# Audio tower on one core: rows and shared-expert results scattered to stores sorted by expert, a dense shared stage, plain tile loads

## The chip, the cores and the metric

The kernel runs on one core of one Trainium2 chip. The time is device microseconds (us) of one execution; lower is better. PE is the matrix engine (PEld its weight load), DVE the vector engine, ACT the scalar engine, POOL the GpSimd engine, SP the engine that here only starts transfers.

## The reference

Everything is fp32. The input is 64 sequences of 375 frames of 128 channels; 374 frames are used.

1. A token mixer: `z0 = tanh(|c0| x x)`; four times `x = tanh(x W_in + b_in)`, `z = tanh((|c| x x) W_out + b_out)`; the mean of the five z, averaged over pairs of frames, gives 187 tokens for each sequence.
2. `h = h + attention(layernorm(h))` with 8 heads; the scores are `xn Q_h xn^T` with a full 128x128 matrix for each head.
3. `h = h + ffn(layernorm(h))`. A gate picks one of 8 experts for each token (its weight is 1):

```python
h = silu(xf @ w1[e].T) * (xf @ w3[e].T)          # 128 -> 512, twice
y = h @ w2[e].T                                  # 512 -> 128
y = y + gelu(xf @ sw1.T) @ sw2.T                 # a shared expert, for every token
```

There are 64 x 187 = 11968 tokens.

## The kernel before

Phase 1 takes the sequences two at a time (32 pairs, 384 columns of which 374 are tokens). `iterations` runs a software pipeline over steps `it`, each with 12 places `n` (0 to 11): in step `it`, PE does the mixer of pair `it+2`, the queries of `it+1`, the scores of `it`, the end of the attention of `it-1` and the gate and ranks of `it-2`. Each engine has this order written out by hand and waits on semaphores. Steps 32 and 33 hold only what is left of the last pairs: softmax, weighted sum, layernorm, gate, rank. The order in each place is the order of the `if` lines.

For each pair, DVE makes the rows `[layernorm(h) | h]` (L645, L775), SP stores them to `row_store` in five transfers (L323), DVE chooses the expert and works out each token's place in that expert's list (`place_rows`, L697 to L709), and POOL scatters the token numbers to `lists` with three indirect transfers (L459), one per 128 rows.

After the last pair DVE builds a table of 101 tiles (L800 to L823): tile t has up to 128 tokens of one expert, `tab_row[t]` says where its list lies and `tab_w[t]` which weights it takes. 

Phase 2 runs over the 101 tiles (`tiles`: 8 unrolled, a loop of 8 to a turn, the rest unrolled). For each tile SP loads 128 token numbers (L337) and the expert's two up-matrices, 256 KB each, into one of four slots (L344); POOL gathers the 128 rows by these numbers (L474); PE transposes them (`rows_T`, L1059); ACT copies them to SBUF (L566); PE multiplies by the up-matrices (`up`, eight matmuls of 128 columns, L1071), by the shared expert's first matrix (`up_shared`, four, L1080), and later by both second matrices (four each, L1092 and L1096) into one PSUM bank. ACT does the tanh of the silu (L573) and the gelu (L579); DVE does the two products (`hidden`, L833 and L838) and adds h (L846); POOL scatters the result to the output by the token numbers (L481). PE's order in `step2(t)` is: up(t+1), up_shared(t+1), rows_T(t+2), both down products of t. 

## Time and profile before

| | |
|---|---|
| median of 3 runs | 1633.92 us (1633.83 to 1635.95) |
| the profiled execution | 1635.0 us, span 1633.3 us |
| PE busy | 96% of the span |
| DVE, ACT, POOL busy | 60%, 53%, 55% |
| mean granted clock of PE | 0.985 of full speed |

The span runs from the first to the last instruction; the profiled execution's own time is 1.7 us longer, and the median of the runs 1.1 us shorter than that time. A matmul of fp32 shows as two instructions. Their ends are modelled, so the distance between starts says what one costs.

### The profile page before, as it was taken

What the parts mean: (1) busy time and instruction counts of PE and PEld (TensorE: products, weight loads), DVE (VectorE), ACT (ScalarE), POOL (GpSimd) and SP (SyncE); (2) the same over time, 40 slices, a digit from 0 to 9 for tenths busy, and PEclk for the clock granted to TensorE, in tenths of its full rate; (3) what the DMA queues carried; (4) which work ended last, traced back from release to release, by engine and by line L of the source; (5) the groups of instructions that cost most, each with busy time, mean ns of one, the idle gap of its engine ahead of it and who ended that gap; (6) DMA issues with size and microseconds to landing.
All of it is one profiled execution on the core that took longest, in us unless ns stands there. A gap on an engine that the chain in (4) does not pass through costs nothing.

```text
span 1633.3 us, 40824 instructions
## 1 busy us (share of the span) xinstructions
PE 1567.6 (96%) x12077; PEld 1340.0 (82%) x12078; DVE 985.5 (60%) x2782; ACT 857.8 (53%) x2002; POOL 895.4 (55%) x1086
## 2 busy tenths in 40 slices
PE   6999999999999999999999999994699999999997
PEld 2787887877878778887788878883699999999997
DVE  2567777777777777777777777786233333333332
ACT  4566666666666666666666666642223322233331
POOL 6555666656666566665666656633244444444442
PEclk9999999999999999999999999997799999999999
DMA  3001000010010000001000010000455555555541
GB/s 131 11 20 30 20 21 25 23 28 19 19 26 22 28 19 19 25 23 28 19 19 24 23 28 20 11 21 20 138 158 160 159 159 157 157 155 157 156 149 50
DMA packets 75191, 101.21 MB, mean 62 GB/s; under 512 B 27365, under 2 KB 39786, under 8 KB 75008
## 3 DMA queue, kind: packets, MB, share of 16 engines
q1 hardware_dynamic: 63408, 81.78, 17.0%
q0 software_dynamic: 11152, 18.46, 3.7%
q8 instruction: 31, 0.51, 0.2%
q14 instruction: 24, 0.20, 0.1%
q10 hardware_dynamic: 576, 0.27, 0.1%
HBM read 82.24 MB, written 19.68 MB: 62 GB/s over the span
## 4 chain that ended last, share of the span: by engine, by line
PE 93%; DVE 2%; DMA 1%; POOL 1%; issue 1%; ACT 0%; SPq 0%; POOLq 0%; DVEq 0%; ACTq 0%
PE side_ps L869 21%; PE score_ps L930 14%; PE side_ps L899 7%; PE bank L1071 6%; PE score_ps L1071 6%; PE bank L1092 6%; PE bank L1080 6%; PE bank L1096 6%; PE bank L949 5%; PE side_ps L901 3%; PE bank L962 3%; PE bank L950 2%; PE bank L966 2%; PE bank L874 2%; PE side_ps L874 1%; PE side_ps L909 1%
## 5 line engine op out<-in xcount | busy, mean ns | idle before, releaser
L406 POOL TENSOR_TENSOR sq<-xl 128x374 f32<-128x374 f32 x256 | 206.4, 810 | 231.4 <-ACT xl L508 228.2
L543 ACT ACTIVATE prob<-score_ps,neg_max 128x187 f32<-128x187 f32 x756 | 272.5, 414 | 65.5 <-DVE neg_max L734 62.9
L930 PE MATMUL score_ps<-xnT,qx 128*128 128x187 f32 x1512 | 304.5, 324 | 0.0
L734 DVE TENSOR_REDUCE neg_max<-score_ps 128x2 f32<-128x374 f32 x378 | 206.5, 546 | 156.6 <-PE score_ps L930 149.3
L930 PEld LDWEIGHTS score_ps<-xnT,qx 128*128 128x128 f32 x1512 | 245.9, 190 | 38.6 <-issue 0.6
L474 POOL DMA_INDIRECT z<-row_store,tile_ids x101 | 103.6, 1026 | 232.8 <-DVE h_raw L846 215.3
L869 PE MATMUL side_ps<-sq,w_out_c 128*128 128x374 f32 x496 | 206.2, 497 | 5.9 <-POOL sq L406 5.1
L446 POOL TENSOR_TENSOR z_sum<-z_sum,z 128x374 f32<-128x374 f32 x192 | 185.4, 979 | 42.4 <-ACT z L508 41.3
L662 DVE COPY qx<-side_ps 128x384 f32<-128x384 f32 x256 | 142.5, 556 | 106.2 <-PE side_ps L901 95.9
L508 ACT ACTIVATE xl<-side_ps,b_in_sb 128x374 f32<-128x374 f32 x248 | 142.1, 573 | 118.6 <-PE side_ps L869 113.7
L508 ACT ACTIVATE z<-side_ps,b_out_sb 128x374 f32<-128x374 f32 x248 | 142.5, 574 | 96.4 <-PE side_ps L869 93.0
L573 ACT ACTIVATE sq<-bank 128x512 f32<-128x512 f32 x101 | 60.3, 597 | 203.8 <-PE bank L1071 203.8
L869 PE MATMUL side_ps<-xl,w_in_sb 128*128 128x374 f32 x372 | 157.9, 506 | 0.3
L899 PE MATMUL side_ps<-xnT,q_sb 128*128 128x256 f32 x512 | 155.5, 385 | 2.5 <-DVE qx L662 2.3
L833 DVE SCALAR_TENSOR_TENSOR sq<-sq,bank 128x512 f32<-128x512 f32 x101 | 69.5, 688 | 135.8 <-ACT sq L573 135.8
L949 PE MATMUL bank<-ident,prob 128*128 128x128 f32 x768 | 146.7, 273 | 0.8 <-ACT prob L543 0.8
L949 PEld LDWEIGHTS bank<-ident,prob 128*128 128x128 f32 x768 | 104.0, 141 | 39.1 <-issue 20.6
L459 POOL DMA_INDIRECT lists<-ids,place_i x96 | 98.1, 1022 | 59.3 <-issue 36.5
L481 POOL DMA_INDIRECT out_rows<-h_raw,tile_ids x101 | 102.8, 1018 | 44.1 <-issue 33.3
L846 DVE TENSOR_TENSOR h_raw<-z,bank 128x128 f32<-128x128 f32 x101 | 29.1, 288 | 158.0 <-PE bank L1096 158.0
L579 ACT ACTIVATE xl<-bank 128x512 f32<-128x512 f32 x101 | 60.3, 597 | 119.8 <-PE bank L1080 119.8
L899 PEld LDWEIGHTS side_ps<-xnT,q_sb 128*128 128x128 f32 x512 | 89.8, 190 | 37.9 <-DVE qx L662 5.3
(149 smaller groups left out, 3205.8 us busy)
## 6 DMA issues: line engine op xcount, KB each, us to landing
up_w<-in_w SPq DMA_DIRECT2D x202, 256.0 KB
xin<-in_xT SPq DMA_DIRECT2D x32, 374.0 KB, 3.0
row_store<-rows SPq DMA_DIRECT2D x64, 128.0 KB
w_sb<-in_w SPq DMA_DIRECT2D x1, 2048.0 KB, 9.7
row_store<-rows SPq DMA_DIRECT2D x32, 64.0 KB
row_store<-rows SPq DMA_DIRECT2D x32, 59.0 KB
tile_ids<-lists SPq DMA_DIRECT2D x101, 0.5 KB
z<-row_store,tile_ids POOLq DMA_INDIRECT x101, 2.8
```

The source lines that it names most:

```text
L406: gp.tensor_tensor(sq[i][:, h, :], xl[i][:, h, :], xl[i][:, h, :], ALU.mult).then_inc(s["squared"], 1)
L446: gp.tensor_tensor(z_sum[:, h, :], left[:, h, :], right[:, h, :], ALU.add)\
L474: gp.indirect_dma_start(got[n % BANKED][:, :], None, row_store, bass.IndirectOffsetOnAxis(ap=tile_ids[n % LISTED][:, :], axis=0), bounds_c ...
L508: act.activation(dst[:, h, :], mix_bank(a, u)[:, 0:FRAMES], ACT.Tanh, bias=bias[:, i:i + 1])\
L543: e = act.activation(prob[hp % 2][:, row, half * SECOND:half * SECOND + TOK], scores_in(c, n)[:, t, :], ACT.Exp, bias=neg_max[:, n % 4, t: ...
L662: dve.tensor_copy(qx[p][:, j // 2, :, HALF * (j % 2):HALF * (j % 2) + HALF], src).then_inc(s["qx_ok"], 1)
L734: dve.tensor_reduce(neg_max[:, n % 4, :], scores_in(c, n), AX.X, ALU.max, negate=True)\
L869: pe.matmul(mix_bank(a, u)[:, 0:FRAMES], w[:, i, :], rhs[:, h, :], start=True, stop=True)\
L899: pe.matmul(out[:, :, main:main + 128], q_sb[:, j, :], xnT[p][:, :].rearrange("p (t n) -> p t n", t=RT)[:, 0::2, :], start=True, stop=True)
L930: v = pe.matmul(out[:, t, :], q, xnT[p][:, half * SECOND:half * SECOND + TOK], start=True, stop=True)
L949: pe.transpose(dst[:, h, 0:128], p[:, h, first:first + 128], ident[:, :])
L1071: m = pe.matmul(up_ps[2 * i + n % 2][:, c * 128:c * 128 + 128], up_w[slot][:, i, c * 128:c * 128 + 128], xgT[n % 2][:, :], start=True, sto ...
```

## The change

- **Rows.** The two halves of a pair lie at columns 0 and 192 (before: 0 and 197). DVE writes the normalized rows into one of two buffers of 132 columns, POOL puts the token number into column 128, and the three indirect transfers of a pair scatter whole rows (528 bytes) to `sorted_rows`, at their place in the expert's region. SP stores h to `h2_store` and the transposed normalized rows to `xn2T_store`, one transfer each. The five row stores, the scatter of numbers and the gather are gone.
- **Shared expert.** It is computed for each pair on 384 columns: SP loads the pair's columns (`load_xs`), PE does four matmuls of 384 columns (`shared_up`), ACT four gelus, PE twelve matmuls of 128 columns (`shared_down`), DVE adds h, which SP has loaded (`load_base`), and POOL scatters the sum to `sorted_y` by the places kept in `place_all` (`scatter_y`, three indirect transfers). The first six up and five down parts stand in steps 32 and 33, the rest behind them. POOL also scatters 16 blocks of filling rows, for the ends of the regions.
- **Expert weights.** All of w1 and w3 (4 MB) is loaded once, during the dense stage, into SBUF that phase 1 used. For each tile ACT copies the expert's w1 block and DVE its w3 block to one of two slots (128x512 each).
- **Tiles.** SP reads a tile's rows and its base (h plus shared result) from the two stores with plain transfers, four tiles ahead; POOL casts column 128 to numbers and scatters the result. PE's order in `step2(t)` is up(t+1), rows_T(t+2), down(t); the down product alternates between two banks.

The core of the diff:

```diff
+SHARED_UP = ((PAIRS, 0), (PAIRS, 4), (PAIRS, 6), (PAIRS, 8), (PAIRS, 11), (PAIRS + 1, 2))
+SHARED_DOWN = ((PAIRS, 4), (PAIRS, 7), (PAIRS, 9), (PAIRS + 1, 1), (PAIRS + 1, 5))
+ADDED = ((PAIRS, 5), (PAIRS, 8), (PAIRS + 1, 0), (PAIRS + 1, 3))
+SENT = ((PAIRS, 9), (PAIRS, 11), (PAIRS + 1, 2), (PAIRS + 1, 5))
+SLOTS = 2
+XS = 4
+BASES = 4
+FIRST_ROWS = PAIRS - 6
...
+            def load_xs(k):
+                if k >= XS:
+                    sp.wait_ge(s["sh_mm"], (k - XS) * NC + NC)
+                sp.wait_ge(s["xn2T_stored"], (k + 1) * 16)
+                sp.dma_start(xs[k % XS], xn2T_store[k * 128:k * 128 + 128, :]).then_inc(xs_in[k % XS], 16)
+            def load_base(k):
+                if k >= BASES:
+                    sp.wait_ge(y_scattered[k % BASES], k // BASES * RT * 16)
+                sp.wait_ge(s["h2_stored"], (k + 1) * 16)
+                sp.dma_start(base[k % BASES], h2_store[k * COLS:(k + 1) * COLS, :].rearrange("(t p) x -> p t x", t=RT))\
+                  .then_inc(base_in[k % BASES], 16)
+            def load_rows(t, n):
+                place_t = sp.value_load(tab_row[0:1, bass.ds(t, 1)], min_val=0, max_val=E * REGION)
+                sp.dma_start(got[n % BANKED], sorted_rows[bass.ds(place_t * 128, 128), :]).then_inc(got_in[n % BANKED], 16)
+                return place_t
+            def load_y(place_t, n):
+                sp.dma_start(y_base[n % BANKED], sorted_y[bass.ds(place_t * 128, 128), :]).then_inc(y_in[n % BANKED], 16)
...
+                    wait(sp, s["h2_ok"], d * 2 + 2)
+                    sp.dma_start(h2_store[bass.ds(d * COLS, COLS), :].rearrange("(t p) x -> p t x", t=RT), h2[1 - par])\
+                      .then_inc(s["h2_stored"], 16)
+                    wait(sp, s["xn2T_ok"], d + 1)
+                    sp.dma_start(xn2T_store[bass.ds(d * 128, 128), :], xn2T[:, :]).then_inc(s["xn2T_stored"], 16)
...
+            for k in range(PAIRS):
+                if 2 <= k < PAIRS - XS:
+                    load_xs(k + XS)
+                if k < 2 * E:
+                    w_sb, w_up = (w1_sb, w1) if k % 2 == 0 else (w3_sb, w3)
+                    part = slice(k // 2 * INNER, k // 2 * INNER + INNER)
+                    sp.dma_start(w_sb[:, part], w_up[:, part]).then_inc(s["up_weights"], 16)
+                if 2 <= k < PAIRS - 2:
+                    load_base(k + 2)
+                if k == FIRST_ROWS:
+                    sp.wait_ge(s["dummy_rows"], 16)
+                    sp.wait_ge(s["dummy_y"], 16)
+                    for par in range(2):
+                        sp.wait_ge(scattered[par], 8 * PAIRS * RT)
+                    sp.wait_ge(s["padded"], 16 * E)
+                    sp.wait_ge(s["table_ok"], 4)
+                    first = [load_rows(t, t) for t in range(BANKED)]
+            for slot in y_scattered:
+                sp.wait_ge(slot, 16 * PAIRS // BASES * RT)
+            sp.wait_ge(s["y_padded"], 16 * E)
+            for t in range(BANKED):
+                load_y(first[t], t)
+            def more_rows(t, n, turn):
+                if has(t + BANKED):
+                    wait(sp, s["tile_ids_ok"], t + 1)
+                    load_y(load_rows(t + BANKED, n), n)
+            tiles(sp, more_rows)
...
+            def scatter_y(k):
+                gp.wait_ge(s["place_kept"], k + 1)
+                gp.wait_ge(s["base_ok"], k + 1)
+                for t in range(RT):
+                    gp.indirect_dma_start(sorted_y,
+                                          bass.IndirectOffsetOnAxis(ap=place_all[:, k * RT + t:k * RT + t + 1], axis=0),
+                                          base[k % BASES][:, t, :], None, bounds_check=E * CAP - 1,
+                                          oob_is_err=False).then_inc(y_scattered[k % BASES], 16)
...
+                wait_apart(gp, got_in[n % BANKED], (turn * (LISTED // BANKED) + n // BANKED + 1) * 16, s["filled"])
+                wait_apart(gp, stored[n % 2], (turn * (LISTED // 2) + n // 2) * 16, s["filled"])
                 wait_apart(gp, s["res_ok"], t + 1, s["filled"])
-                gp.indirect_dma_start(out, bass.IndirectOffsetOnAxis(ap=tile_ids[n][:, :], axis=0),
+                gp.tensor_copy(tile_ids[n % 2][:, :], got[n % BANKED][:, D:D + 1]).then_inc(s["tile_ids_ok"], 1)
+                wait_apart(gp, s["tile_ids_ok"], t + 1, s["filled"])
+                gp.indirect_dma_start(out, bass.IndirectOffsetOnAxis(ap=tile_ids[n % 2][:, :], axis=0),
                                       res[n % 2][:, :], None, bounds_check=ROWS - 1,
                                       oob_is_err=False).then_inc(stored[n % 2], 16)
...
+            for k in range(PAIRS):
+                if k >= 2:
+                    act.wait_ge(s["ysh_mm"], k - 1)
+                for c in range(NC):
+                    act.wait_ge(s["sh_mm"], k * NC + c + 1)
+                    act.activation(shared_of(k, c), sh_ps[c][:, 0:COLS], ACT.Gelu).then_inc(s["gelu_ok"], 1)
...
+            def up_copy(t, n):
+                if has(t):
+                    w = act.value_load(tab_w[0:1, bass.ds(t, 1)], min_val=0, max_val=(E - 1) * INNER)
+                    wait(act, s["up_mm"], (t - SLOTS) * 2 + 2)
+                    act.activation(up_w[n % SLOTS][:, 0, :], w1_sb[:, bass.ds(w, INNER)], ACT.Copy)\
+                       .then_inc(s["w1_ok"], 1)
...
+            def add_shared(k):
+                y = ysh_ps[k % 2]
+                dve.wait_ge(base_in[k % BASES], (k // BASES + 1) * 16)
+                dve.wait_ge(s["ysh_mm"], k + 1)
+                dve.tensor_tensor(base[k % BASES], base[k % BASES],
+                                  y[:, 0:COLS].rearrange("p (t n) -> p t n", t=RT), ALU.add).then_inc(s["base_ok"], 1)
...
+                    w = dve.value_load(tab_w[0:1, bass.ds(t, 1)], min_val=0, max_val=(E - 1) * INNER)
+                    wait(dve, s["up_mm"], (t - SLOTS) * 2 + 2)
+                    dve.tensor_copy(up_w[n % SLOTS][:, 1, :], w3_sb[:, bass.ds(w, INNER)]).then_inc(s["w3_ok"], 1)
...
+                up_copy(t + 2, n + 2)
                 hidden(t + 1, n + 1)
                 wait(dve, stored[n % 2], (turn * (LISTED // 2) + n // 2) * 16)
                 wait(dve, s["down_mm"], t + 1)
-                dve.tensor_tensor(res[n % 2][:, :], got[n % BANKED][:, D:2 * D], y_ps[:, 0:D], ALU.add)\
+                wait(dve, y_in[n % BANKED], (turn * (LISTED // BANKED) + n // BANKED + 1) * 16)
+                dve.tensor_tensor(res[n % 2][:, :], y_base[n % BANKED], y_ps[n % 2][:, 0:D], ALU.add)\
                    .then_inc(s["res_ok"], 1)
...
+            def shared_up(k):
+                if k == 0:
+                    pe.wait_ge(s["shared_weights"], 32)
+                    pe.wait_ge(s["exp_ok"], PAIRS * STEPS)
+                pe.wait_ge(xs_in[k % XS], (k // XS + 1) * 16)
+                for c in range(NC):
+                    if k > 0:
+                        pe.wait_ge(s["gelu_ok"], (k - 1) * NC + c + 1)
+                    pe.matmul(sh_ps[c][:, 0:COLS], sw1_sb[:, c * 128:c * 128 + 128], xs[k % XS],
+                              start=True, stop=True).then_inc(s["sh_mm"], 1)
+            def shared_down(k):
+                if k == 0:
+                    pe.wait_ge(s["pTA_ok"], PAIRS * 4)
+                    pe.wait_ge(s["pTB_ok"], PAIRS * 8)
+                elif k >= 2:
+                    pe.wait_ge(s["base_ok"], k - 1)
+                y = ysh_ps[k % 2]
+                for t in range(RT):
+                    for c in range(NC):
+                        if t == 0:
+                            pe.wait_ge(s["gelu_ok"], k * NC + c + 1)
+                        m = pe.matmul(y[:, t * 128:t * 128 + 128],
+                                      shared_of(k, c)[:, t * 128:t * 128 + 128],
+                                      sw2_sb[:, c * 128:c * 128 + 128], start=(c == 0), stop=(c == NC - 1))
+                m.then_inc(s["ysh_mm"], 1)
...
+            for k in range(len(SHARED_UP), PAIRS):
+                shared_up(k)
+                if k < PAIRS - 1:
+                    shared_down(k - 1)
...
             def step2(t, n, turn):
-                w = expert(t)
-                up(t + 1, n + 1, turn)
-                up_shared(t + 1, n + 1)
+                up(t + 1, n + 1)
+                w = pe.value_load(tab_w[0:1, bass.ds(t, 1)], min_val=0, max_val=(E - 1) * INNER)
                 rows_T(t + 2, n + 2, turn)
-                wait(pe, s["gelu_ok"], t + 1)
-                wait(pe, s["res_ok"], t)
-                for c in range(NC):
-                    pe.matmul(y_ps[:, 0:D], shared[n % 2][:, c * 128:c * 128 + 128],
-                              sw2_sb[:, c * 128:c * 128 + 128], start=(c == 0), stop=False)
+                wait(pe, s["res_ok"], t - 1)
                 wait(pe, s["hid_ok"], t + 1)
                 for c in range(NC):
-                    m = pe.matmul(y_ps[:, 0:D], hidT[n % 2][:, c * 128:c * 128 + 128],
-                                  w2_sb[:, bass.ds(w + c * 128, 128)], start=False, stop=(c == NC - 1))
+                    m = pe.matmul(y_ps[n % 2][:, 0:D], hidT[n % 2][:, c * 128:c * 128 + 128],
+                                  w2_sb[:, bass.ds(w + c * 128, 128)], start=(c == 0), stop=(c == NC - 1))
                 m.then_inc(s["down_mm"], 1)
             rows_T(0, 0, 0)
-            up(0, 0, 0)
-            up_shared(0, 0)
+            shared_down(PAIRS - 2)
             rows_T(1, 1, 0)
+            shared_down(PAIRS - 1)
+            pe.wait_ge(s["expert_weights"], 16)
+            pe.wait_ge(s["table_ok"], 4)
+            up(0, 0)
             tiles(pe, step2)
```

## Rows read from the trace of the kernel before

**Rows 1.** The page's first line.

```profile
span 1633.3 us, 40824 instructions
```

**Rows 2.** Stretches (us): length, busy time of each engine, granted clock, DMA share, GB/s.

```profile
core 0: us, PE busy (x) PEld busy (x) DVE busy (x) ACT busy (x) POOL busy (x), PEclk, DMA share, GB/s
100.00:1100.00 1000.00, 997.21 (x7312) 803.75 (x7310) 746.92 (x2241) 653.38 (x1552) 616.21 (x779) 1.00 0.09 23
1116.00:1156.00 40.00, 7.09 (x77) 5.47 (x76) 15.66 (x76) 0.87 (x2) 9.27 (x14) 0.59 0.14 36
1156.00:1162.00 6.00, 5.40 (x26) 4.89 (x26) 1.38 (x2) 2.25 (x4) 2.39 (x3) 0.58 0.82 248
1180.00:1400.00 220.00, 220.00 (x1974) 220.00 (x1973) 79.86 (x144) 65.61 (x146) 98.53 (x97) 1.00 0.52 158
```

**Rows 3.** Timeline of the drain: start, length, engine, line, instruction, idle time before it.

```profile
1115.26 0.72 ACT L543 ACTIVATE prob<-side_ps,neg_max 128x187 f32<-128x187 f32 x2 [0.26 <-DVE neg_max L734]
...
1124.28 0.90 PE L874 MATMUL bank<-ident,oT 128*128 128x128 f32 x3 [4.24 <-DVE next_place L701]
...
1150.08 0.37 SPq L337 DMA_DIRECT2D tile_ids<-lists  x1
...
1152.99 1.06 POOL L474 DMA_INDIRECT z<-row_store,tile_ids  x1 [11.11 <-DMA tile_ids<-lists]
...
1156.22 0.45 PE L1059 MATMUL side_ps<-ident,z 128*128 128x128 f32 x1 [19.72 <-DMA z<-row_store,tile_ids]
```

**Rows 4.** Timeline of one tile in phase 2, from one up part to the next.

```profile
1405.24 0.97 PEld L1071 LDWEIGHTS bank<-xn,up_w 128*128 128x128 f32 x8
...
1406.13 0.97 PEld L1071 LDWEIGHTS score_ps<-xn,up_w 128*128 128x128 f32 x8
...
1406.44 0.60 ACT L573 ACTIVATE sq<-bank 128x512 f32<-128x512 f32 x1 [2.02 <-PE bank L1071]
...
1407.07 0.69 DVE L833 SCALAR_TENSOR_TENSOR sq<-sq,bank 128x512 f32<-128x512 f32 x1 [1.16 <-ACT sq L573]
...
1407.96 0.69 DVE L838 SCALAR_TENSOR_TENSOR sq<-sq,score_ps 128x512 f32<-128x512 f32 x1 [0.20 <-DVE sq L833]
...
1408.92 0.97 PEld L1096 LDWEIGHTS bank<-w_sb,sq 128*128 128x128 f32 x8
...
1409.82 0.97 PEld L1071 LDWEIGHTS bank<-xn,up_w 128*128 128x128 f32 x8
...
1410.20 0.29 DVE L846 TENSOR_TENSOR h_raw<-z,bank 128x128 f32<-128x128 f32 x1 [1.55 <-PE bank L1096]
```

**Rows 5.** Timeline of PE in phase 1, a 374-column matmul and what follows it.

```profile
601.40 0.79 PE L869 MATMUL side_ps<-xl,w_in_sb 128*128 128x374 f32 x2
602.03 0.80 PE L930 MATMUL score_ps<-xnT,qx 128*128 128x187 f32 x4
```

**Rows 6.** Timeline of POOL: the second of a pair's three scatters.

```profile
480.95 0.97 POOL L459 DMA_INDIRECT lists<-ids,place_i  x1 [0.30 <-issue]
```

**Rows 7.** SP's instructions of two lines: ns min/median/max, first and last start.

```profile
L336 SPq TENSOR_LOAD <-tab_row x101: 263/271/482, 1149.1 to 1596.5; - x101
L337 SPq DMA_DIRECT2D tile_ids<-lists x101: 332/333/371, 1150.1 to 1597.2; - x101
```

**Rows 8.** Timeline of the end, and SP's instruction behind its last wait.

```profile
1623.14 0.29 DVE L846 TENSOR_TENSOR h_raw<-z,bank 128x128 f32<-128x128 f32 x1 [2.27 <-PE bank L1096]
1624.22 0.96 POOL L481 DMA_INDIRECT out_rows<-h_raw,tile_ids  x1 [1.59 <-DVE h_raw L846]
...
L127 SPq COMPARE_BRANCH  x1: 38/38/38, 1626.3 to 1626.3; - x1
```

**Rows 9.** Timeline of DVE and POOL: an SBUF operation beside a busy POOL, and without.

```profile
585.73 2.67 DVE L775 TENSOR_SCALAR rows<-rows,mv,rstd 128x128 f32<-128x128 f32 x3
585.62 1.92 POOL L446 TENSOR_TENSOR z_sum<-z_sum,z 128x374 f32<-128x374 f32 x2
...
1130.51 0.86 DVE L775 TENSOR_SCALAR rows<-rows,mv,rstd 128x128 f32<-128x128 f32 x3 [3.34 <-POOL rstd L431]
```

More of the change, by code:

```diff
@@ L144, in tower @@
         gate_sb = sb("gate_sb", [128, E])
-        up_w = [sb(f"up_w{i}", [128, 2, INNER]) for i in range(STAGED)]
+        wide = sb("wide", [128, 2 * E * INNER])
+        up_w = [sb(f"up_w{i}", [128, 2, INNER]) for i in range(SLOTS)]
         w2_sb = sb("w2_sb", [128, E * INNER])
@@ L174, in tower @@
         xnT = [sb(f"xnT{i}", [128, COLS]) for i in range(2)]
-        qx = [sb(f"qx{i}", [128, HEADS // 2, 2, COLS]) for i in range(2)]
+        QX = HEADS * COLS
+        qx = [wide[:, i * QX:i * QX + QX].rearrange("p (h b n) -> p h b n", h=HEADS // 2, b=2) for i in range(2)]
         xv = [sb(f"xv{i}", [128, 2, HEADS, VW]) for i in range(2)]
@@ L187, in tower @@
         attn = sb("attn", [128, RT * 4, HD])
-        rows = sb("rows", [128, RT, 2 * D])
+        rows = [sb(f"rows{i}", [128, RT, IDW + D]) for i in range(2)]
+        h2 = [r[:, :, IDW:IDW + D] for r in rows]
+        pad_row = sb("pad_row", [128, IDW])
         st2 = sb("st2", [128, RT, 6])
@@ L352, in _ @@
-            sp.wait_ge(s["table_ok"], 4)
-            for t in range(STAGED, LISTED - AHEAD + STAGED):
-                stage(t, t % STAGED)
-                load_ids(t + AHEAD - STAGED, t + AHEAD - STAGED, 0)
-            first = LISTED - AHEAD + STAGED
-            with sp.Fori(0, TURNS) as turn:
-                for n in range(LISTED):
-                    stage(turn * LISTED + (first + n), (first + n) % STAGED)
-                    load_ids(turn * LISTED + (LISTED + n), n, turn + 1)
-            for t in range(first + TURNS * LISTED, TILES):
-                stage(t, t % STAGED)
-                u = t + AHEAD - STAGED
-                if u < TILES:
-                    load_ids(u, u % LISTED, u // LISTED)
+                if isinstance(it, int) and it == PAIRS:
+                    sp.wait_ge(s["hT_tr"], PAIRS)
+                    sp.wait_ge(s["xv_mm"], PAIRS)
+                    sp.wait_ge(s["score_mm"], PAIRS * STEPS)
+                    for k in range(2):
+                        load_base(k + 2)
+                        load_xs(k + XS)
@@ L411, in step @@
                     i, m = divmod(n, 3)
+                    if isinstance(it, int) and (it, n) in SENT:
+                        scatter_y(SENT.index((it, n)))
                     if runs(a) and m == 0:
@@ L463, in _ @@
             iterations(gp, step)
[L466 to L476 removed]
+            gp.wait_ge(s["pad_ok"], 1)
@@ L598, in _ @@
             dve.memset(pooled[:, :], 0.0)
+            for r in rows:
+                dve.memset(r[:, :, D:IDW], 0.0)
             for p in range(2):
@@ L643, in merge @@
                 if g == 0:
-                    wait(dve, s["rows_stored"], pair * 80)
-                dve.tensor_tensor(rows[:, :, D + 64 * g:D + 64 * g + 64],
+                    wait(dve, s["h2_stored"], (pair - 1) * 16)
+                dve.tensor_tensor(h2[p][:, :, 64 * g:64 * g + 64],
                                   h_res[p][:, :, 64 * g:64 * g + 64],
@@ L929, in scores_of @@
                         q = qx[p][:, hp, half, 256 * t:256 * t + 128]
-                    v = pe.matmul(out[:, t, :], q, xnT[p][:, half * SECOND:half * SECOND + TOK], start=True, stop=True)
+                    v = pe.matmul(out[:, t, :], q, xnT[p][:, half * HALF:half * HALF + TOK], start=True, stop=True)
                 v.then_inc(s["score_mm"], 1)
@@ L1065, in up @@
                 wait(pe, s["xgT_ok"], t + 1)
+                if isinstance(t, int) and t == 0:
+                    pe.wait_ge(s["gelu_ok"], PAIRS * NC)
+                    pe.wait_ge(s["base_ok"], PAIRS - 1)
+                if isinstance(t, int) and t == 1:
+                    pe.wait_ge(s["base_ok"], PAIRS)
                 wait(pe, s["hid_ok"], t - 1)
-                slot = n % STAGED
-                pe.wait_ge(up_in[slot], (turn * (LISTED // STAGED) + n // STAGED + 1) * 32)
-                for i in range(2):
+                for i, ok in enumerate(("w1_ok", "w3_ok")):
+                    wait(pe, s[ok], t + 1)
@@ L1070, in up @@
                     for c in range(NC):
                         m = pe.matmul(up_ps[2 * i + n % 2][:, c * 128:c * 128 + 128],
-                                      up_w[slot][:, i, c * 128:c * 128 + 128], xgT[n % 2][:, :], start=True, stop=True)
+                                      up_w[n % SLOTS][:, i, c * 128:c * 128 + 128], xgT[n % 2][:, :],
+                                      start=True, stop=True)
                     m.then_inc(s["up_mm"], 1)
-            def up_shared(t, n):
-                if not has(t):
-                    return
-                wait(pe, s["gelu_ok"], t)
-                for c in range(NC):
-                    m = pe.matmul(sh_ps[:, c * 128:c * 128 + 128], sw1_sb[:, c * 128:c * 128 + 128],
-                                  xgT[n % 2][:, :], start=True, stop=True)
-                m.then_inc(s["sh_mm"], 1)
```

240 lines of the change are left out of this document (132 added, 108 removed).

## Prediction

> **What bounds the kernel now.** I read the stretches first. In phase 1 PE is busy 997 of 1000 us, in phase 2 all 220 of 220, both at a granted clock of 1.00, that is 2.4 GHz; between them lies a drain, 1116 to 1156, with 7.09 us of PE work in 40 us at a mean clock of 0.59 [rows 2]. So PE's work sets the time, except in the drain. There the timeline shows what PE waits for: a 4.24 us wait in the last pair's chain, then 19.72 us until the first gathered tile is there, with the table and the lists to be fetched in between [rows 3]. The clock comes back only some time after PE has resumed: 1156 to 1162 still has 0.58, nearly the lower level of 1.2 GHz [rows 2].
>
> The timeline of a tile gives PE's prices. Four matmuls of 128 columns take 0.89 us (1405.24 to 1406.13), and a tile has 20 of them plus a transpose in 4.58 us (to 1409.82) [rows 4]: 5 x 0.893, which leaves 0.11 for the transpose. 101 x 4.58 = 463 us is phase 2.
>
> **Phase 1.** PE's work is the same. Off PE, POOL keeps three indirect transfers per pair; one costs 0.97 us with four bytes a row [rows 6] and 0.96 to 1.06 with whole rows in phase 2 [rows 3, 8], so at most 0.3 us more per pair. POOL is busy 616 of 1000 us and DVE 747 [rows 2]; PE covers that and the added 128x3 addition of DVE. SP starts two stores instead of five. Its new wait for the transposed rows (place 11) has the next load of x behind it; that load is issued one place into the following step and its data is used a whole pair step later, so it costs nothing. I take no change up to the last exp of pair 31, which ends at 1115.98 [rows 3].
>
> **The drain and the dense stage.** An up part is four matmuls of 384 columns. A 374-column one takes 0.63 us (601.40 to 602.03) [rows 5], so 384 take 0.647 and the part 2.59. A down part is twelve of 128 columns, 3 x 0.893 = 2.68. Together 5.27, for 32 pairs 168.5 us. (Before, the same products were 8 of the 20 in each tile: 101 x 1.79 = 180.4 us.)
>
> The first six up and five down parts, 29 us, stand between the waits of the drain. The rest of the attention there is 7.09 us as profiled, of which some 3 us ran at the low clock; at full clock 5.5 (an estimate). The chain of routing, 1116 to 1156, is no longer in front of anything for the next 140 us. What idles is what PE still waits for in order: the last pair's copies by ACT and DVE before the weighted sum, the first gelus (a table load, two or three 0.6 us gelus before PE's second up part can go on), the ranks. I take 3 us.
>
> Behind it PE goes from part to part if the others keep up with 5.27 us. ACT: four gelus, at most 4 x 0.60 (the 512-wide tanh [rows 4]) = 2.4. DVE: one addition, at most 0.69. POOL: three indirect transfers at 0.97 + 0.30 [rows 6] after a wake-up of 0.79 (1623.43 to 1624.22 [rows 8]), 4.6; for the 16 pairs with filling rows 5.9, a lag of some 10 us, more than half of it made up later. SP queues the next columns and weights behind its wait for a scatter; the columns are four pairs ahead and the bases two, so 10 us are covered. All this lies beside PE.
>
> **The change of stage.** After the last down part come one addition (0.69), the last scatters (POOL frees itself from pair 30 about 2.6 us in; last start 5.1, landing 2.1 after it, as 1624.22 to 1626.3 shows [rows 8]), SP's wait for them and the first base load (2.1 from issue to use: 1150.08, with a wake-up of 0.79 before 1152.99 [rows 3]): about 10 us. The first result could have been added 5 us after that down part. PE has tiles 0 to 2 to go on with, but DVE's copy for tile 3 is queued behind the addition of tile 0, and PE waits for it. I take 4 us once.
>
> **A tile.** PE: twelve matmuls and a transpose, 2.68 + 0.11 = 2.79 us. The question is whether something else is slower.
> - The hidden chain: tanh starts 1.20 after the up part, gate 0.63 later, the product 0.89 later and 0.69 long [rows 4], 3.41; PE's down(t) stands 4.67 behind up(t).
> - ACT: value load, copy, tanh, transposed rows: 0.7 + 3 x 0.60 at most = 2.5. The value load is SP's: 1596.5 to 1597.2, of which 0.27 the load [rows 7].
> - POOL: 0.30 for the waits, a cast of at most 0.29, a wake-up of 0.79, the transfer 0.96 to 1.06: 2.34 to 2.44.
> - The copied weights, for which PE now waits: a slot is free when up(t) ends and wanted when up(t+2) starts, 0.11 + 0.89 + 1.78 + 0.11 + 0.89 = 3.78 later; a value load and a copy take at most 0.7 + 0.69 behind the addition, and what queues behind them on DVE is the gate product, which has 1.2 to spare.
> - The result buffer: addition 0.29, cast and scatter to landing 0.4 + 0.79 + 2.1: 3.6, every two tiles, 5.58.
> - The row slots: down(t) starts, the addition ends 1.57 later [rows 4], cast 0.4, SP's value load 0.7, landing 2.1: 4.77; rows_T(t+4) stands 5.45 behind. This is the tightest loop, 0.7 to spare.
> - DVE: the trace has no 512-wide copy from SBUF to SBUF. Bounds: 0.69, a 512-wide operation with a PSUM operand [rows 4], and 0.29, a 128-wide one from SBUF (0.86 for three) [rows 9]; I take 0.5, between the two, as neither is near. The cycle is copy + 0.89 + 0.69 + either the addition (0.29), if the value load runs beside it, or 0.7 in line: 2.16 to 2.97, with 0.5 in the middle 2.4 to 2.8.
>
> So I take PE's 2.79 for all 101 tiles, 281.8 us. A rule of the Trainium skill bears on the copy: VectorE: DVE Perf Modes, section "Mode 2×_2P", says that an fp32 copy with both ends in SBUF moves two elements a cycle, which would make it an estimated 0.4 us and DVE's cycle 2.3 to 2.7; no row here shows it.
>
> **The sum.** 1116.0 + 5.5 + 168.5 + 3 + 281.8 + 4 = 1578.8; the last product waits 0.7 more for its hidden values (3.41 against 2.67 of matmuls left). From the end of the last matmul to the end of the span were 10.6 us (addition 0.39 behind it, 1623.14 to 1633.3 [rows 1, 8]); with the cast 10.9. Span 1590.4, against 1633.3. The profiled execution's time is 1.7 longer, the median 1.1 shorter than that: **1591 us**, 43 less. Most of it is the drain: 40 us with 7 of work become 8.5; the shared products give 12, the change of stage takes 4, the tail and the last product 1; the low clock at the first tiles gives the rest.
>
> **Rivals.**
> 1. *DVE becomes the bound of a tile.* If the copy costs 0.69 and the value load stands in line, the cycle is 2.97: 101 x 0.18 = 18 more, 1609. For it: four large operations and a value load in one order, with 0.2 us gaps between dependent ones even now [rows 4]. Against it: the idle times of DVE before now are all waits for PE or ACT. 0.2.
> 2. *The copies and POOL hold each other up; the kernel gets slower.* In phase 1 an SBUF operation of DVE took 0.89 each (2.67 for three) while POOL ran its additions, and 0.29 with POOL quiet [rows 9]: 0.60 for one hold. Phase 2 so far has no such operation on DVE; the change puts one in each tile, beside an indirect transfer. With 0.60 on the full cycle of 2.97 a tile takes 3.57: 101 x 0.78 = 79 more, 1670. From 3.21 on (43/101 above PE's 2.79) the change loses, that is from a hold of 0.24. Against it: POOL's indirect transfer is no addition of two SBUF operands, and the order puts the copy (behind an addition) ahead of the scatter, which first needs the cast. The Trainium skill has this against the change: SBUF — State Buffer, section "Who interferes with whom", says that a copy in DVE's two-port mode and POOL lock each other out for a whole instruction. The trace agrees for POOL's additions (0.89 against 0.29); no row shows it for an indirect transfer. By that rule the loser waits for up to a whole indirect transfer, 0.96 to 1.06 [rows 3, 8], so a tile could take 2.97 + 1.06 and the kernel 125 us more than forecast, 1716. 0.2, of which 0.16 slower, 0.03 within 0.2% and 0.01 just faster.
> 3. *The drain is not filled*, or the stage change costs more: PE's order is fixed, and each wait holds the shared parts behind it. If a third of the 40 us stays idle and the clock sinks for it, 15 more: 1606. 0.1.
>
> Forecast with PE as the bound: 0.5.
>
> **How the numbers follow.** The likeliest case by itself reaches from 1582 (no idle in the drain and no stall between the stages, 7 us, and the spread of the runs shown, 2) to 1600 (0.09 us more per tile). With rivals 1 and 3 it holds 0.8, and 1630 covers these when they add up. What a run of this kernel can tell from no change is 0.2%, 3.3 us. Faster 0.81, same 0.03, slower 0.16.
>
> **What would show it.** In the profile after: PE near full from 1116 on, with no stretch at 0.6; 5.3 us from up part to up part; a tile at 2.8 us with matmuls back to back. Rival 1 shows as a DVE without gaps and PE waiting for a copy or a product; rival 2 as DVE copies or POOL transfers that take longer than alone, with PE's clock perhaps below 1; rival 3 as PE idle before 1160. A tile of 2.8 and a late start would say that the stages, not the tiles, were misjudged.

## The result and the profile after

The changed kernel took 1650.68 us (median of four runs, 1647.52 to 1652.79) against 1634.59 for the kernel before: a ratio of 1.0096, 95% interval 1.0078 to 1.0114. It is slower by 1%, where 1591 us and a gain of 2.7% were forecast, and above the 1630 us that the forecast still covered. The profiled execution took 1647.52 us with a span of 1645.8. The page of the changed kernel, its first lines and one of its DMA queues (packets, MB, share of the 16 engines' time):

```profile
span 1645.8 us, 40525 instructions
## 1 busy us (share of the span) xinstructions
PE 1577.4 (96%) x11485; PEld 1307.8 (79%) x11486; DVE 1039.2 (63%) x2954; ACT 931.5 (57%) x2131; POOL 914.7 (56%) x1199
...
q14 instruction: 86, 0.70, 0.1%
```

The stretches of the changed kernel, in the columns of [rows 2]: phase 1, the drain, the dense stage, the tiles.

```profile
100.00:1100.00 1000.00, 971.04 (x6925) 775.88 (x6924) 709.34 (x2147) 621.68 (x1479) 593.25 (x749) 0.98 0.09 27
...
1165.00:1205.00 40.00, 38.41 (x266) 29.98 (x266) 17.52 (x82) 16.51 (x35) 18.53 (x21) 1.00 0.43 135
1205.00:1325.00 120.00, 120.00 (x729) 95.64 (x729) 15.50 (x30) 44.53 (x91) 85.09 (x87) 1.00 0.47 146
1400.00:1600.00 200.00, 200.00 (x1795) 200.00 (x1795) 142.65 (x288) 108.04 (x216) 83.38 (x143) 1.00 0.24 71
```

From the drain on the profile looks nearly as the prediction drew it: the 40 us drain has 38.4 us of PE work at full clock, where [rows 2] had 7.09, and the dense stage and the tiles are PE from end to end. The first row is the surprise. Phase 1, where no change was taken, lost 26 us of PE's busy time against [rows 2] and fell to a clock of 0.98. PE's and DVE's waits in that stretch (us in all, times, longest):

```profile
PE side_ps L1041 <- DVE wide L758: 28.5, 11, 2.7
```

```profile
DVE pT L837 <- issue: 32.2, 7, 4.7
DVE pT L837 <- PE bank L1082: 18.6, 8, 4.5
```

Eleven waits of PE, 2.6 us each: DVE's loop has twelve turns of two pair steps, so eleven branches back. The timeline of one of them (an fp32 matmul shows as two records, a transpose as one):

```profile
614.82 0.56 DVE L758 COPY wide<-side_ps 128x384 f32<-128x384 f32 x1 [0.73 <-PE side_ps L1033]
...
615.29 0.55 DVE L895 COPY xn2T<-bank 128x384 f32<-128x384 f32 x1
...
619.03 0.27 PE L1082 MATMUL bank<-ident,prob 128*128 128x128 f32 x1
620.22 0.56 DVE L837 COPY pT<-bank 128x384 f32<-128x384 f32 x1 [4.38 <-PE bank L1082]
...
621.75 1.26 PE L1041 MATMUL side_ps<-v_sb,xnT 128*128 128x128 f32 x6 [2.45 <-DVE wide L758]
...
622.80 1.45 PE L1001 MATMUL side_ps<-sq,w_out_c 128*128 128x374 f32 x2
624.05 0.64 PE L1081 MATMUL bank<-ident,prob 128*128 128x128 f32 x2
```

L895 is the last operation of a turn and L837 the first of the next. DVE stands 4.38 us between them, PE has no copied operand to go on with from 619.3, and when it goes on its clock is down: one 374-column matmul takes 1.25 us from its start to the next here, and 0.63 in [rows 5]. The granted clock is 0.60 of full speed from 621.75 to 624.05 and 0.55 from there to 625.79, near its lower level of 1.2 GHz, and 1.00 behind that. The view names a PE line behind DVE's wait, but nothing that L837 needs came so late: the transposes that it copies ended at 615.1. The eleven turns as a whole, in the changed kernel and then in a16 (the first experiment below, where the eleven stops are gone), with the same 5458 matmul records of PE:

```profile
251.68:1051.94 800.26, 771.59 (x5458) 614.94 (x5458) 560.44 (x1695) 490.32 (x1168) 470.79 (x595) 0.97 0.09 27
```

```profile
252.82:1004.11 751.29, 751.12 (x5458) 600.83 (x5458) 570.99 (x1695) 492.65 (x1168) 470.87 (x595) 1.00 0.09 29
```

Of the 49 us between them PE stands still for 28.5 more, and for 20.5 it is busy longer with the same work, at a mean clock of 0.97.

The trace has the register and branch instructions too, and the packets of queue 14, which carry instructions; these the timeline view leaves out. Times in us, with DVE's instructions counted from its first:

```
changed kernel, one branch back        b4_l8 (below), one branch back
612.77  packet, 8,192 bytes            322.23  packet
615.02  branch (the turn's last)       324.25  branch
616.01  packet                         325.24  packet
617.83  instruction 1 of the new turn  327.00 to 327.34  instructions 1 to 5
618.41  packet                         327.61  packet
620.13  instruction 2                  329.35  instruction 6
620.80  packet                         330.01  packet
651.21  packet                         361.29  packet
```

DVE waits for its own code. Behind the branch a packet starts after 1.0 us and the first instruction runs 1.8 us after that; the next instruction needs the next packet, 2.4 us on. Between 250 and 1000 us the changed kernel fetches 53 such packets, five a turn; the kernel before has one, ahead of its first branch back.

### The profile page after: what moved, and what is told of

It reads as the page before. It is cut to its first block and busy times, and to the rows that moved or that the text cites. A ratio compares the mean times of both kernels' runs of the same rounds, so it can differ in the third digit from the quotient of the medians.

```text
span 1645.8 us, 40525 instructions
## 1 busy us (share of the span) xinstructions
PE 1577.4 (96%) x11485; PEld 1307.8 (79%) x11486; DVE 1039.2 (63%) x2954; ACT 931.5 (57%) x2131; POOL 914.7 (56%) x1199
## 5 line engine op out<-in xcount | busy, mean ns | idle before, releaser
L1062 PE MATMUL score_ps<-xnT,wide 128*128 128x187 f32 x1512 | 308.1, 327 | 0.0
L1062 PEld LDWEIGHTS score_ps<-xnT,wide 128*128 128x128 f32 x1512 | 249.4, 193 | 38.6 <-issue 0.6
L758 DVE COPY wide<-side_ps 128x384 f32<-128x384 f32 x256 | 142.3, 556 | 105.1 <-PE side_ps L1033 99.6
L625 ACT ACTIVATE wide<-score_ps,neg_max 128x187 f32<-128x187 f32 x378 | 136.3, 415 | 88.0 <-DVE neg_max L842 85.8
L625 ACT ACTIVATE prob<-score_ps,neg_max 128x187 f32<-128x187 f32 x378 | 135.9, 413 | 25.9 <-DVE neg_max L842 25.7
L541 POOL DMA_INDIRECT sorted_rows<-rows,place_i x96 | 98.9, 1030 | 80.4 <-issue 40.6
L1031 PEld LDWEIGHTS side_ps<-xnT,q_sb 128*128 128x128 f32 x512 | 89.6, 190 | 40.3 <-DVE wide L758 8.7
L1239 PE MATMUL score_ps<-xn,up_w 128*128 128x128 f32 x808 | 108.1, 277 | 3.4 <-DVE up_w L952 3.4
L1033 PEld LDWEIGHTS side_ps<-xnT,q_sb 128*128 128x128 f32 x512 | 97.3, 190 | 13.2
L1239 PE MATMUL bank<-xn,up_w 128*128 128x128 f32 x808 | 107.6, 276 | 0.0
L837 DVE COPY pT<-bank 128x384 f32<-128x384 f32 x128 | 70.6, 551 | 53.7 <-issue 32.2
L1239 PEld LDWEIGHTS score_ps<-xn,up_w 128*128 128x128 f32 x808 | 99.6, 194 | 3.6 <-DVE up_w L952 3.6
```

The source lines that it names most:

```text
L541: gp.indirect_dma_start(sorted_rows, bass.IndirectOffsetOnAxis(ap=place_i[par][:, t:t + 1], axis=0), rows[par][:, t, 0:IDW], None, bounds_ ...
L625: e = act.activation(prob[hp % 2][:, row, half * HALF:half * HALF + TOK], scores_in(c, n)[:, t, :], ACT.Exp, bias=neg_max[:, n % 4, t:t + 1])
L758: dve.tensor_copy(qx[p][:, j // 2, :, HALF * (j % 2):HALF * (j % 2) + HALF], src).then_inc(s["qx_ok"], 1)
L1031: pe.matmul(out[:, :, main:main + 128], q_sb[:, j, :], xnT[p][:, :].rearrange("p (t n) -> p t n", t=RT)[:, 0::2, :], start=True, stop=True)
L1062: v = pe.matmul(out[:, t, :], q, xnT[p][:, half * HALF:half * HALF + TOK], start=True, stop=True)
L1239: m = pe.matmul(up_ps[2 * i + n % 2][:, c * 128:c * 128 + 128], up_w[n % SLOTS][:, i, c * 128:c * 128 + 128], xgT[n % 2][:, :], start=True ...
```

## Experiments

**Is it the place, the length, or the added waits?** DVE's loop counts 258 instructions a turn before and 265 after: the second addition into the list of places, with its register work, and the two new waits. The packets inside a turn fall 128 instructions apart, the size of 8,192 bytes. Theory 1: code is kept in pieces of 128, the engine keeps three of them over a branch, and the 265 lie so that they touch four. Theory 2: 265 are too many. Theory 3: the waits for scatters and stores do it. The first kernel, a16, puts 32 waits that are already met ahead of the loop. Two of them share one instruction, so the loop moves by 16 instructions, and nothing else changes.

```diff
+            for _ in range(32):
+                dve.wait_ge(s["dve_const"], 3)
             iterations(dve, step)
```

> The changed kernel with 32 waits that are already met put ahead of VectorE's loop over the pairs; they make 16 more instructions there, and nothing inside the loop is changed. In the trace of the changed kernel VectorE's instructions are fetched in packets of 8,192 bytes, and inside a turn of the loop a fetch falls at the 134th and at the 262nd of its 265 instructions, 128 apart; right behind the branch back three more follow and VectorE stands still for some 4 us. Theory 1, the place: the 265 instructions now reach four pieces of 128 instructions, by four at the one end and five at the other, and the engine keeps three of them over the branch; moved by 16, they lie in three pieces. Then no piece is fetched again in the loop and the 50 us are back: 1600 us (1594 to 1605). Theory 2, the length: 265 instructions are too many wherever they lie: 1650 us, five packets a turn. Theory 3, the added waits for the row scatters and the stored transposes, or the wider scatter, hold VectorE: all of them are still there, 1650 us.

The second adds, in the same place and also inside the loop:

```diff
                 for n in range(STEPS):
+                    if not isinstance(it, int) and n % 1 == 0:
+                        for _ in range(4):
+                            dve.wait_ge(s["dve_const"], 3)
```

> The kernel of the run before with 48 more instructions (met waits, two to four at each of the 24 places) inside the loop, 313 instead of 265 a turn, on VectorE alone. Theory 1, the place: 313 instructions that begin some 12 behind the start of a piece still end within the third: no fetch in the loop, and since TensorE ends last in this stage the 48 cost next to nothing, 1600 us (1594 to 1612). Theory 2, the length: five packets a turn or more, at least 1650 us. Theory 3: 1650 us.

a16 took 1598.26 us (ratio 0.9778, 0.9762 to 0.9794), a16_l48 1597.52 (0.9774, 0.9758 to 0.9790). Neither fetches a packet between 250 and 1000 us. The page of a16, the stretch of phase 1, and DVE at the branch:

```profile
span 1595.9 us, 40541 instructions
...
q14 instruction: 32, 0.25, 0.1%
```

```profile
100.00:1100.00 1000.00, 998.04 (x7301) 802.47 (x7300) 758.37 (x2266) 652.15 (x1549) 615.62 (x779) 1.00 0.09 28
```

```profile
594.63 0.55 DVE L895 COPY xn2T<-bank 128x384 f32<-128x384 f32 x1
595.09 0.55 DVE L837 COPY pT<-bank 128x384 f32<-128x384 f32 x1
```

The 4.38 us between the two copies are gone, and with 48 instructions more than the changed kernel's loop they stay gone: length and waits fall, the place stands.

**The same on the kernel before.** Eight instructions inside its loop make 266; ahead of it stand 4 in one kernel and 16 in the other.

```diff
+            for _ in range(8):                        # 32 in b16_l8
+                dve.wait_ge(s["dve_const"], 4)
             iterations(dve, step)
...
                 for n in range(STEPS):
+                    if not isinstance(it, int) and n % 3 == 0:
+                        for _ in range(2):
+                            dve.wait_ge(s["dve_const"], 4)
```

> The kernel before with 4 met instructions ahead of VectorE's loop and 8 inside it (266 a turn instead of 258), nothing else. Theory 1, the place: in the kernel before a piece's fetch falls some 9 instructions behind the loop's start, so a loop that begins 4 later and is 8 longer reaches four pieces by about 5 at each end: five packets a turn and the loss of the changed kernel, 1634 + 50 = 1684 us (1670 to 1690). Theory 2, the length: the same 1684 us, since 266 is more than the 265 of the changed kernel. Theory 3: nothing of the change is in it, 1634 us.

> The kernel of the run before with 16 instead of 4 met instructions ahead of the loop and the same 266 a turn. Theory 1, the place: the loop begins some 7 behind the start of a piece and ends within the third: no fetch in the loop, 1634 us (1632 to 1640). Theory 2, the length: 1684 us. Theory 3: 1634 us.

b4_l8 took 1676.49 us (1.0246, 1.0216 to 1.0275), b16_l8 1634.94 (1.0004, 0.9995 to 1.0014). So the kernel before can be given most of the loss (42 us) with nothing of the change in it, and the same 266 instructions cost nothing 12 further on.

**Where the step lies.** a3 and a8, then a2 and a1, have 3, 8, 2 and 1 instructions ahead of the changed kernel's loop.

> The changed kernel with 3 instructions (met waits) ahead of VectorE's loop instead of the 16 that took the refetching away. In the changed kernel the third fetch of a turn falls 4 instructions ahead of the branch back, and the first lies 128 ahead of the second, at most a few behind the loop's start. Theory 1, the place: moved by 3 the loop still begins in the last instructions of a piece and ends in the fourth: five packets a turn, 1650 us. Rival: the engine's first instructions, or the 8 to 16 waits as such, are what helped, whatever the place: something between 1598 and 1650 us.

> The same with 8 instructions ahead of the loop. Theory 1, the place: the loop begins some 4 behind the start of a piece, three pieces, no packet in the loop: 1598 us. Rival as in the run before: something between 1598 and 1650 us.

> The changed kernel with 2 instructions ahead of VectorE's loop. 3 were enough, so the piece in which the loop then begins starts at most 3 behind the start of the changed kernel's loop, and at least 1 behind it. Theory 1, the place: 1600 or 1650 us and nothing between, with no packet or five packets a turn. A theory by which each instruction ahead of the loop helps by a share: 1615 us or so.

> The same with 1 instruction ahead of the loop. Theory 1, the place: 1600 or 1650 us, and if the run with 2 gave 1650, this one too. So the step from 1650 to 1600 lies at one single instruction, between 0 and 1, 1 and 2, or 2 and 3. By shares: 1630 us or so.

One run each: 1600.4, 1600.9, 1596.97 and 1598.74 us, none with a packet in the loop. The number for a3 was wrong: I took the start of a packet for the moment at which the engine enters a piece, and it comes up to 1 us later, some instructions on. For the same reason a16's expectation has four and five instructions outside three pieces, where it is one and eight. The step lies between 0 and 1: one instruction that does nothing, run once, takes 50 us away. The changed kernel's loop begins with its first instruction in the last place of a piece.

**A loop that is too long by itself, and no loop.** 120 instructions inside the loop (10 instead of 4 waits in a16_l48's edit), and DVE's steps written out:

```diff
-            iterations(dve, step)
+            for it in range(-2, PAIRS + 2):
+                step(it, it % 2)
```

> The changed kernel with 16 instructions ahead of the loop and 120 more inside it, 385 a turn: it begins some 13 to 15 behind the start of a piece, and three pieces of 128 end 369 to 371 instructions on, so it reaches the fourth by its length. Theory 1, the place, with three pieces kept over the branch: the refetching is back, 54 to 60 packets between 250 and 1000 us, and 1640 to 1660 us. If the engine keeps four pieces over the branch: none, and 1598 to 1605 us, as with 48 more.

> The changed kernel, nothing put ahead, with VectorE's loop over the pairs written out: all 34 steps stand one behind the other, some 200 instructions less in all than the turns made, and no branch. Theory 1: without a branch back the pieces come in order, one packet every 128 instructions, fetched while the engine works on the piece before; no wait, 1597 us (1593 to 1601). Rival: each fetch costs VectorE a wait, branch or not, two in a turn of 68 us: 1597 + 10 to 30 us.

a16_l120 took 1609.62 us in one run, with 54 packets; unrolled 1597.99 (0.9773, 0.9757 to 0.9789), with 14 packets one behind the other and no wait for them. The first refetches as theory 1 says, but lost 11 us and not 50. All loops together, in DVE's recorded instructions, numbered from 0 in the order of their starts; pieces begin at 318 and every 128 from there, as a1 and the changed kernel fix it:

```
kernel          loop        in the first piece  pieces  packets 250-1000  a turn us   time us
before          309 to 566            9            3            1            68.09    1634.59
changed         317 to 581            1            4           53            72.75    1650.68
a1              318 to 582          128            3            0            68.29    1598.74
a16             333 to 597          113            3            0            68.30    1598.26
a16_l48         333 to 645          113            3            0            68.30    1597.52
a16_l120        333 to 717          113            4           54            69.56    1609.62
b4_l8           313 to 578            5            4           54            72.03    1676.49
b16_l8          325 to 590          121            3            0            68.09    1634.94
```

What a refetch costs depends, in these three kernels, on how far the first packet reaches. With 113 instructions in the first piece the second packet is there in time, and a turn loses 1.3 us; with 1 or 5 DVE waits for two packets, and a turn loses 4.4 or 3.9. In b4_l8 five instructions run between the two waits, in the changed kernel one (the listing above), just as the column has it. PE's waits in phase 1, a16_l120 and then b4_l8:

```profile
PE side_ps L1046 <- DVE wide L758: 9.3, 11, 1.0
```

```profile
PE side_ps L914 <- DVE qx L662: 24.4, 11, 2.9
```

**What the filled drain is worth.** From here on all kernels have a16's edit. no_fill puts the whole dense stage behind the drain.

```diff
-SHARED_UP = ((PAIRS, 0), (PAIRS, 4), (PAIRS, 6), (PAIRS, 8), (PAIRS, 11), (PAIRS + 1, 2))
+SHARED_UP = ()
...
-                if k < PAIRS - 1:
+                if 0 < k < PAIRS - 1:
                     shared_down(k - 1)
```

SHARED_DOWN, ADDED and SENT are emptied in the same way.

> The changed kernel with 16 instructions ahead of the loop, and the six up and five down parts of the shared expert taken out of the drain: the whole dense stage follows the last instruction of the attention on TensorE. In the trace of before that is at 1136.4, 20 us behind the last exp; the dense stage takes 168.5 us by the prediction's price, and its first parts run at the lower clock, some 3 us: end of the dense stage at 1308 instead of the 1293.3 of the kernel with the parts in the drain, so 1598 + 15 = 1613 us (1608 to 1619). Rival: the parts in the drain hardly matter, because the dense stage covers the routing chain (20 us of the 40 us drain) anyway and VectorE's and ScalarE's copies run free of the gelus: 1598 to 1604 us. Rival on the other side: the drain is the whole gain, 1630 us.

1610.66 us (0.9862, 0.9847 to 0.9877), 12.4 more than a16. PE in its drain:

```profile
1129.31 0.90 PE L1008 MATMUL bank<-ident,rows 128*128 128x128 f32 x3 [6.82 <-DVE rows L884]
...
1134.24 2.91 PE L1133 MATMUL score_ps<-sq,sw_sb 128*128 128x384 f32 x4
1136.94 2.19 PE L1133 MATMUL side_ps<-sq,sw_sb 128*128 128x384 f32 x4
1138.97 1.45 PE L1133 MATMUL score_ps<-sq,sw_sb 128*128 128x384 f32 x4
```

The attention's last work on PE ends at 1134, behind a wait of 6.82 us, and the dense stage follows at once, at the lower clock at first (2.91 us against 1.45 for the same two matmuls, four records). The 19.72 us that PE waited for the first gathered tile are gone without any part in the drain, since the dense stage covers that chain. So of the 36 us by which a16 beats the kernel before, 24 are left without any part in the drain, and 12 belong to the parts placed inside.

**The change of stage.** In a16 PE waits here longest, behind DVE's wait for the first tile's shared rows:

```profile
1303.66 0.29 DVE L977 TENSOR_TENSOR h_raw<-z,bank 128x128 f32<-128x128 f32 x1 [5.33 <-DMA z<-sorted_y]
1304.43 0.43 DVE L954 COPY up_w<-wide 128x512 f32 x1 [0.48 <-issue]
```

```profile
1304.91 1.44 PE L1241 MATMUL score_ps<-xn,up_w 128*128 128x128 f32 x8 [3.22 <-DVE up_w L954]
1306.78 0.47 PE L1225 MATMUL bank<-ident,z 128*128 128x128 f32 x1 [0.43 <-DMA z<-sorted_rows]
1307.04 2.00 PE L1253 MATMUL bank<-w_sb,sq 128*128 x8
```

lag1 adds a tile's shared rows one tile later and gives it room:

```diff
-BANKED = 4
+BANKED = 8
...
-        y_ps = (d_ps, b_ps)
+        y_ps = (d_ps, b_ps, mix_ps, b_ps)
...
                 hidden(t + 1, n + 1)
+                if not isinstance(t, int) or t > 0:
+                    add(t - 1, n - 1, turn)
...
-                wait(pe, s["res_ok"], t - 1)
+                wait(pe, s["res_ok"], t - 3 if n % 2 == 0 else t - 1)
```

> The changed kernel with 16 instructions ahead of the loop, and the change of stage relieved: VectorE adds the shared result of a tile one tile later, behind the hidden values of the next; a third bank takes results, and eight row slots instead of four. In the kernel without this VectorE waits 5.3 us for the first tile's shared rows, TensorE 3.2 us for the weights that VectorE copies behind that addition, and the 25 matmuls after it take 3.9 instead of 2.4 us at the lower clock. Theory: both go, 3.2 + 1.5 + some 0.4 for a late row: 1598 - 5 = 1593 us (1590 to 1596). Rival: the wait only moves to the next instruction that needs the late rows, and nothing is won: 1596 to 1600 us.

1592.46 us (0.9746, 0.9733 to 0.9759), 5.8 less than a16. The same 15 us in a16 and in lag1, and what is left of the wait:

```profile
1295.00:1310.00 15.00, 11.35 (x87) 10.85 (x87) 7.42 (x15) 5.15 (x10) 6.27 (x9) 0.89 0.21 64
```

```profile
1295.00:1310.00 15.00, 14.02 (x123) 13.59 (x122) 10.03 (x20) 7.41 (x16) 6.60 (x10) 1.00 0.27 79
```

```profile
1304.66 1.16 PE L1246 MATMUL score_ps<-xn,up_w 128*128 128x128 f32 x8 [0.66 <-DVE up_w L954]
```

lag1 is the fastest kernel here, 42 us under the kernel before.

## Why the prediction was wrong

The step that failed is "**Phase 1.** ... I take no change up to the last exp of pair 31". It counted the operations, the queues and the waits that the change adds to DVE's loop, and left out that they are also code, in a loop. Seven instructions more in the loop and eight more ahead of it moved its first instruction into the last place of a piece and its end into a fourth piece. Each of eleven branches back then costs 4.45 us over a16 (72.75 against 68.30): 49 us. 28.5 of them are PE waiting for DVE, 20.5 the lower clock behind each wait (PE busy 771.6 us instead of 751.1 with the same matmuls). The trace of before had packets of 8,192 bytes at DVE's instructions 317 and 446, some 128 apart, and by the table above a loop that ends 7 instructions short of a fourth piece; with 15 more ahead of that end it should have been a rival.

With that gone, a16 can be held against the steps one by one (its span 1595.9, the forecast's 1590.4):

- *Phase 1*, last exp ended at 1115.98 in the forecast, at 1118.56 in a16. A turn takes 0.2 us longer (68.30 against 68.09) with PE busy throughout. It lies at one queries product in each pair step: PE's weight load for it waits for DVE's copy 22 times, 3.7 us in all, where it waited twice before, 0.7 us. That copy stands behind DVE's rows (L884), and these start 0.52 to 0.65 us after the copy ahead of them, where it was 0.47. The change put its wait for the row scatter just there; that this wait is the reason is likely, but no run leaves it out.
- *Drain and dense stage*, 5.5 + 168.5 + 3 = 177 us: the first tile's up part starts at 1293.27, 174.7 after that exp. Right within 2.3 us.
- *A tile*, 2.79 us with PE as the bound: PE is busy 200 of 200 us in the changed kernel, at full clock, and a turn of eight tiles takes 22.3 us from branch to branch of DVE, 2.79 each. Right, and *rival 1* with it is refuted. The DVE lines of a16 between 1400 and 1580 (busy us, mean ns, idle before):

```profile
L967 DVE SCALAR_TENSOR_TENSOR sq<-sq,score_ps 128x512 f32<-128x512 f32 x65 | 44.8, 688 | 11.5 <-DVE sq L962 11.1
L962 DVE SCALAR_TENSOR_TENSOR sq<-sq,bank 128x512 f32<-128x512 f32 x64 | 44.0, 687 | 9.5 <-ACT sq L673 9.4
L954 DVE COPY up_w<-wide 128x512 f32 x64 | 27.4, 427 | 30.5 <-PE bank L1241 29.2 <-issue 1.3
```

  The copy, taken as 0.5 between 0.29 and 0.69, takes 0.43, and waits for PE, not PE for it. That is near the estimate of 0.4 that the prediction worked out from the Trainium skill, VectorE: DVE Perf Modes, section "Mode 2×_2P".
- *Rival 2*, the hold between that copy and POOL, gave 1670 and the sign that came out, for another reason. Against the indirect transfers it costs nothing here. In a16 two copies lie wholly inside the record of a transfer; they take 0.43 us like all 101, and the transfers 0.97, as in [rows 6], and 1.04:

```profile
1292.16 0.97 POOL L484 DMA_INDIRECT sorted_y<-pooled,place_all  x1 [1.85 <-DVE pooled L825]
1292.58 0.43 DVE L954 COPY up_w<-wide 128x512 f32 x1 [0.33 <-issue]
...
1295.97 1.04 POOL L484 DMA_INDIRECT sorted_y<-xnT,place_all  x1 [0.30 <-issue]
...
1296.47 0.43 DVE L954 COPY up_w<-wide 128x512 f32 x1
```

  Against POOL's cast the hold does show. In lag1 34 casts start while a copy runs; each ends about 0.04 us behind its copy and takes 0.28 to 0.44 us, where the other 67 take 0.18 to 0.20:

```profile
1333.24 0.43 DVE L954 COPY up_w<-wide 128x512 f32 x1
1333.27 0.44 POOL L563 CAST tile_ids<-z 128x1 int32<-128x1 f32 x1 [0.77 <-DVE h_raw L981]
...
1336.05 0.18 POOL L563 CAST tile_ids<-z 128x1 int32<-128x1 f32 x1 [0.51 <-DVE h_raw L981]
```

  So the mechanism exists, but here it was POOL that waited, for 0.26 us at most, and PE did not wait for POOL. The copies kept their 0.43 us, but for one of 101 in lag1 (0.57).
- *The change of stage*, 4 us: the mechanism was named rightly (DVE's copy queued behind the first addition), the size was small. 3.22 of waiting, 0.43 for a late row and the low clock behind them; without most of it lag1 is 5.8 faster. From the first up part to the last matmul a16 needs 290.5 us, where the forecast had 286.5 for the tiles, this change and the last wait: 4 of the 5.5 us by which the span was missed.
- *The tail*, 10.9 us from the last matmul: 1583.8 to 1595.9 is 12.1. From the last addition to its transfer, with the cast between, it is 1.72 us where [rows 8] had 1.08, and from the transfer's start to the end of the span 10.3 where it was 9.1; the cast's part was counted with 0.3, the rest was not foreseen, and its cause was not looked into.

```profile
1583.89 0.29 DVE L977 TENSOR_TENSOR h_raw<-z,bank 128x128 f32<-128x128 f32 x1 [1.38 <-DMA out_rows<-h_raw,tile_ids]
1584.61 0.20 POOL L563 CAST tile_ids<-z 128x1 int32<-128x1 f32 x1
1585.61 0.97 POOL L565 DMA_INDIRECT out_rows<-h_raw,tile_ids  x1 [0.80 <-POOL tile_ids L563]
```

- *Rival 3*, a drain not filled: 38.4 of 40 us are PE work. Refuted for the change as made; no_fill, with no part at all in the drain, costs 12 us, where the rival gave 15 for a third of it idle.

The mechanism by which the kernel was to gain was right and is worth 36 us (a16); the loss that hid it lay in the one stage whose change was put at nothing.

The Trainium skill, Runtime: NRT & Kernel Launch, section "Instruction fetch mechanics", says that a taken branch to a target that isn't in the engine's window forces a fetch before execution goes on. The trace agrees: 1.0 us from branch to packet and 2.8 us to the first instruction. It gives the window as two blocks of 256 instructions; the runs differ on DVE: packets of 128, and no fetch as long as a loop touches three of them. With blocks of 256 whose bounds include one at 318, a16_l120 (333 to 717) would lie in two blocks and fetch nothing; it fetched 54 times.

## What to carry to other kernels

Code in a loop has a place as well as a length: after any edit to an engine's loop, or ahead of it, look whether instruction packets fall inside the loop's time, and if they do, shift the loop by an instruction or write it out before the edit is judged. An engine that idles at the first operation of each turn, with a releaser that was long done, is the sign. Before a change is given up for its time, compare the stages that it should not have touched: here all of the loss lay there, and the change itself is worth 2.2%.

## What the runs showed of the hardware

On DVE instructions are fetched 128 at a time (8,192 bytes); a loop that touches three such pieces runs without fetches, up to 313 instructions here, and one that touches four fetches five packets a turn, at 265 as at 385. The first two packets behind a branch follow each other by 2.4 to 2.7 us. PE's loop, with 1,140 recorded instructions a turn (496 matmuls, 644 weight loads and others), fetched nothing while it ran: a16 has no packet at all between 250 and 1000 us. Behind a stop of 2.45 us PE's granted clock was 0.60 and then 0.55 of full speed until 625.79, and a 374-column matmul took 1.25 us from start to start instead of 0.63, so that eleven stops of 2.6 us cost 49 us and not 28; in a16_l120, whose eleven stops are at most 1.0 us, the granted clock of 100 to 1100 stayed at 1.00. A cast of POOL that starts during DVE's 512-wide copy from SBUF to SBUF ends 0.04 us behind it (lag1), while an indirect transfer of POOL beside the same copy took 0.97 and 1.04 us (a16).
